# Queries and keys of a convolution layer made in four row groups at once

**Profiler page.** The page is one execution under the profiler, slowest core; times in us unless marked ns, Lnnn a source line. Parts: engine busy times, 40 slices in busy tenths (PEclk is TensorE's granted clock), DMA queues, the critical chain, the costliest instruction groups (busy, mean ns, idle before and its releaser), DMA issues. The chain is left out here.

```text
span 5544.8 us, 59652 instructions
## 1 busy us (share of the span) xinstructions
PE 5079.1 (92%) x20391; PEld 2308.6 (42%) x20391; DVE 3857.8 (70%) x7259; ACT 2123.5 (38%) x3395; POOL 1278.8 (23%) x1066
## 2 busy tenths in 40 slices
PE   6999999999314899999999998699999999999999
PEld 2333333333113444444444444255555554444444
DVE  3766676666687899999999997056666664045656
ACT  2333333333000666666666665133333332331111
POOL 0000000000000011111111111488788771700000
PEclk9999999999656999999999999799999999999999
DMA  4243342210000343343344333222122211226765
GB/s 192 94 168 144 130 179 98 112 57 20 13 0 31 87 115 111 109 122 115 108 116 120 113 111 83 82 56 53 52 56 52 56 50 56 59 64 224 225 221 186
DMA packets 345454, 560.29 MB, mean 101 GB/s; under 512 B 95920, under 2 KB 170644, under 8 KB 344504
## 3 DMA queue, kind: packets, MB, share of 16 engines
q1 hardware_dynamic: 232880, 286.30, 17.4%
q0 software_dynamic: 77696, 200.59, 10.8%
q10 hardware_dynamic: 34568, 69.49, 3.5%
HBM read 308.37 MB, written 247.66 MB: 100 GB/s over the span
## 5 line engine op out<-in xcount | busy, mean ns | idle before, releaser
L2220 PE MATMUL tail_k_h<-tail_X,tail_w 128*128 128x512 f32 x2048 | 913.9, 599 | 19.8 <-DMA tail_T<-t2F 12.7
L1889 POOL DMA_INDIRECT tail_G<-table,tail_src_i x512 | 795.9, 1555 | 208.1 <-issue 154.2
L2331 ACT ACTIVATE tail_H<-tail_k_h,tail_b 128x512 f32<-128x512 f32 x512 | 349.4, 687 | 894.1 <-PE tail_k_h L2220 893.9
L2231 PE MATMUL tail_k_o<-tail_H,tail_w 128*128 128x512 f32 x1472 | 646.7, 592 | 0.0
L1950 DVE TENSOR_TENSOR tail_hot<-tail_lanes,tail_digits 128x16384 bf16<-128x16384 bf16 x48 | 417.3, 8694 | 260.1 <-PE tail_k_counts L2208 258.4
L2220 PEld LDWEIGHTS tail_k_h<-tail_X,tail_w 128*128 128x128 f32 x2048 | 385.6, 191 | 495.2 <-issue 467.3
L414 PE MATMUL conv_pH<-conv_Y,conv_ffn 128*128 128x512 f32 x1024 | 498.1, 616 | 5.0 <-DVE conv_Y L330 2.8
L2231 PEld LDWEIGHTS tail_k_o<-tail_H,tail_w 128*128 128x128 f32 x1472 | 279.7, 190 | 352.1 <-issue 352.1
L562 ACT ACTIVATE conv_H<-conv_pH,conv_ffn_b 128x512 f32<-128x512 f32 x256 | 175.9, 687 | 460.4 <-PE conv_pH L414 460.4
L2322 ACT ACTIVATE tail_YS<-tail_k_o,tail_b_c 128x512 f32<-128x512 f32 x184 | 126.5, 688 | 505.2 <-PE tail_k_o L2231 505.2
L414 PEld LDWEIGHTS conv_pH<-conv_Y,conv_ffn 128*128 128x128 f32 x1024 | 179.4, 190 | 299.3 <-issue 215.9
(11 more groups left out here) (401 smaller groups left out, 8467.0 us busy)
## 6 DMA issues: line engine op xcount, KB each, us to landing
running<-conv_nothing POOLq DMA_DIRECT2D x32, 3072.0 KB, 21.4
ssm_CB<-cumT SPq DMA_DIRECT2D x128, 512.0 KB, 5.0
early<-tail_YS ACTq DMA_DIRECT2D x92, 512.0 KB
tail_YE<-early SPq DMA_DIRECT2D x23, 2048.0 KB, 16.9
ssm_EB<-ecumT SPq DMA_DIRECT2D x224, 128.0 KB, 3.9
tail_ge<-gates SPq DMA_DIRECT2D x23, 1024.0 KB, 9.0
conv_X<-x POOLq DMA_DIRECT2D x16, 1024.0 KB
t<-conv_X SPq DMA_DIRECT2D x16, 1024.0 KB, 4.0
```

The costliest lines, as they stand in the source:

```text
L1889: pool.indirect_dma_start(G[u][:, c, :], None, D["table"], bass.IndirectOffsetOnAxis(ap=src_i[u][:, c:c + 1], axis=0), bounds_check=M - 1, ...
L2220: mm = pe.matmul(k_h[m % 3][:, :], w1[:, x, k, f * P:(f + 1) * P], X[j % 2][:, k, :], start=(k == 0), stop=(k == CH - 1))
L2231: mm = pe.matmul(k_o[o][:, :], w2[:, x, f, o * P:(o + 1) * P], H[x % 2][:, f, :], start=(f == 0), stop=(f == FT - 1))
L2331: act.activation(H[x % 2][:, f, :], k_h[m % 3][:, :], ACT.Gelu, bias=b1[:, x, f:f + 1]).then_inc(M_["gelu_in"], 1)
```

**Old kernel.**

| | before |
|---|---|
| device time, median of 3 | 5552.59 us (5551.75 to 5554.05) |
| the profiled execution | 5546.57 us |
| its span | 5544.8 us |
| TensorE matmuls (PE) busy | 5079.1 us, 92% of the span |
| VectorE (DVE) busy | 3857.8 us, 70% |
| ScalarE (ACT) busy | 2123.5 us, 38% |
| GpSimd (POOL) busy | 1278.8 us, 23% |

**Task.**

```python
xn = group_norm(x)                      # 32 groups of 8 channels
s = sigmoid(fc2 @ relu(fc1 @ mean(xn)))
xg = xn * s                             # gate of each channel
attn_part, rest = xg[:, :32], xg[:, 32:]
qkv = conv1x1(attn_part, qkv_w, qkv_b)  # 32 channels -> 16 + 16 + 32
q, k, v = qkv[:, :16], qkv[:, 16:32], qkv[:, 32:]
attn = softmax(q.T @ k * 16 ** -0.5)    # 1024 x 1024 for each image
out = conv1x1(v @ attn.T, proj_w, proj_b)
y = concatenate([out, rest])
x = x + ffn2 @ relu(ffn1 @ y + b1) + b2 # 256 -> 1024 -> 256
```

**Modification.** Before, queries (slot 0) and keys (slot 1) are made from rows 0 to 31 of Y, each in two products of 32 rows, 128 columns of weights and 512 pixels. After, all four products stand in slot 0, each in a row group of its own and with a PSUM bank of its own. For that, ScalarE writes a new tile Y4 from the first 32 channels of X in four activations ahead of Y: the halves of the pixels in row groups 0 and 1, and the same again in 2 and 3. The weights stand in the four row groups accordingly. The queries' and keys' product now waits for Y4, and the wait for Y moves to the values' product in slot 5. ScalarE's extraction of queries and keys stays in slots 0 and 1.

```diff
-        wqk = sb("wqk", [SC, 8 * SC])
+        wqk, Y4 = sb("wqk", [P, P]), sb("Y4", [P, HALF])
...
             def attend(b, s):
-                if s in (0, 1):
-                    pe.wait_ge(y_done, b + 1)
+                if s == 0:
+                    pe.wait_ge(y4_done, b + 1)
                     if b >= 1:
                         pe.wait_ge(y0_done, 2 * b)
-                    for j in range(2):
-                        mm = pe.matmul(pA[:, s * HW + j * HALF:s * HW + (j + 1) * HALF], wqk[:, s * P:(s + 1) * P], Y[b % 3][0:SC, 0, j * HALF:(j + 1) * HALF], start=True, stop=True)
+                    for g in range(4):
+                        rows = slice(g * SC, (g + 1) * SC)
+                        mm = pe.matmul(pA[:, g * HALF:(g + 1) * HALF], wqk[rows, :], Y4[rows, :], start=True, stop=True)
                     mm.then_inc(qk_done, 1)
                 if s == 5:
                     pe.wait_ge(ex_done, b + 1)
+                    pe.wait_ge(y_done, b + 1)
...
                 if part == 3:
                     act.wait_ge(scale_done, b + 1)
+                    if b >= 1:
+                        act.wait_ge(qk_done, b)
+                    for g in range(4):
+                        ins = act.activation(Y4[g * SC:(g + 1) * SC, :], X[b % 3][0:SC, 0, g % 2 * HALF:(g % 2 + 1) * HALF], ACT.Identity, bias=shift[0:SC, 0:1], scale=scale[0:SC, 0:1])
+                    ins.then_inc(y4_done, 1)
...
             def attend(b, s):
                 if s in (0, 1):
-                    act.wait_ge(qk_done, 2 * b + s + 1)
+                    act.wait_ge(qk_done, b + 1)
```

More of the change, by code:

```diff
@@ L155, in phase_conv @@
         fc1_done, f1_done, fc2_done, ex_done = sem("fc1_done"), sem("f1_done"), sem("fc2_done"), sem("ex_done")
-        y_done, qk_done, qk_in, v_done, vT_in = sem("y_done"), sem("qk_done"), sem("qk_in"), sem("v_done"), sem("vT_in")
+        y_done, y4_done, qk_done, qk_in, v_done, vT_in = sem("y_done"), sem("y4_done"), sem("qk_done"), sem("qk_in"), sem("v_done"), sem("vT_in")
         s_done, max_done, maxT_done, maxT_in, nmax_in = sem("s_done"), sem("max_done"), sem("maxT_done"), sem("maxT_in"), sem("nmax_in")
@@ L2435 @@
         fc2=np.asarray(L0_conv_fc2_w).T, fc2_b=vector_tiles(L0_conv_fc2_b),
-        wqk=np.concatenate([twice(qkv[:AD].T)] * 2 + [twice(qkv[AD:2 * AD].T)] * 2, 1), wv=qkv[2 * AD:].T,
+        wqk=np.concatenate([np.concatenate([twice(part.T)] * 2, 1) for part in (qkv[:AD], qkv[AD:2 * AD]) for _ in range(2)], 0), wv=qkv[2 * AD:].T,
         bqk=np.concatenate([twice(qkv_b[None, :AD])] * 2 + [twice(np.append(qkv_b[AD:2 * AD], np.float32(1))[None])] * 2, 1).reshape(2, P).T, bv=on_all(qkv_b[2 * AD:]),
```

**Estimate beforehand.** The prediction took TensorE as the limit in the changed stage: 2.7 us saved in each of 16 images makes 43 us, plus a microsecond or two in the first, giving 5509 us, range 5499 to 5528 us.

**Effect.** The edit hardly moved the run time (-0.43%).

The changed kernel takes 5528.28 us (median of 6 runs, 5520.81 to 5533.02) against 5552.17 us before (6 runs, 5550.26 to 5554.05). The ratio is 0.9957 with a 95% interval of 0.9944 to 0.9969: it is faster by 24 us, a little over half of the 44 us that were forecast, and the time lies just above the forecast range, which ended at 5528 us.

The account below looks back on a forecast made before the run.

Parts of the forecast that it names:

- What TensorE saves: Queries' and keys' products: two groups of 1.91 us become about 1.1 us, gaining 2.7 us per image, 43 us in 16.
- The microsecond or two more that were expected of the first image: Queries' and keys' products of the first image: extra gain because its records run at the low clock, up to 1217 ns.
- ScalarE's new work hidden: Four added ScalarE activations, 0.6 to 0.7 us each, 2.6 us together, fit in 5.29 us idle before the next relu.
- the distance from score products to that wait isn't changed, so I hold it unlikely: At TensorE's wait for the maxima's DMA: unchanged distance makes waiting out the gained 2.7 us unlikely; slower by over 0.2%: 0.03.
- the dismissed case: TensorE waits the gained 2.7 us for the maxima's DMA, then low clock costs 1.5 us in 16 images: 5576 us.

**Why the prediction was half right.**

The forecast was 5509 us, 44 us less than before, by TensorE's saving of 2.7 us in each of 16 images; measured were 5528.28 us, 24 us less. The main cause of the difference is a DMA: the change moved the small transfers that TensorE waits for back into bulk transfers, and that cost 29 us in eight of the images.

**What TensorE saves: right.** The four products in four row groups and four banks take 1.07 us where the two groups took 3.82 us. In the six later images of the stage, which nothing disturbs, the period from store to store fell by 2.81 us, from 84.24 to 81.43 us in all but the last. With the disturbance taken out of both kernels, the change is worth 45.6 us (5542.49 against 5496.91), 39.3 us of it in the traces of fourteen images. The microsecond or two more that were expected of the first image did not come: its first score products start at 35.50 in place of 38.09 us, 2.6 us earlier. The Trainium skill, TensorEngine Tiling (Array Packing), under Key Properties, says that different tiles of the array can load weights and multiply in parallel; the trace agrees, with eight records in 1.14 us where four took 1.98.

**ScalarE's new work hidden: right, with its size too low.** The four activations were estimated at 2.6 us together and take 3.29 us, but the idle time that they use was 5.29 us, and in the undisturbed images nothing waits for them.

**The step that failed: "the distance from score products to that wait isn't changed, so I hold it unlikely".** The forecast had named what happened: TensorE waits for the DMA that writes the scores' maxima into the queries, and then runs at the low clock. It dismissed this by looking at the wrong distance. The one from the score products to the products that wait is TensorE's own, and is unchanged (26.2 us in both traces, the wait taken off). The one that counts runs from the store of an earlier image to the maxima: GpSimd's zero fills of tables of a later stage, three of 3 MB for each image, are issued once that store has landed, and the DMA engines are busy with them and with the loads ahead of them for some 28 us (in one image from 536.94 to about 565 us). The saved 2.8 us lie within this distance, which fell from 29.90 to 27.09 us. The maxima's four DMAs of 4 KB went out 2.0 to 6.5 us ahead of the fills' end before, and go out 5.0 to 8.0 us ahead of it now, while TensorE is ready for them 4.74 us after the first goes out. The sign stood in the trace of before: five of the eight images had such a wait already, of 1.29 to 3.00 us, and the forecast took up the longest of them alone.

**The main cause of the missing gain, and its size.** In the eight images with these fills TensorE's waits for the maxima rose from 8.9 to 23.7 us, and the time at the low clock behind them from 3.6 to 18.0 us. Together that is 29 us, more than the 22.5 us that the same eight images save (8 times 2.81): they became 6.7 us longer, and the gain in the profiled execution came from the six undisturbed images (16.9 us), the first ones (5.1 us) and the last (1.7 us). The fills were shown to be the cause from both sides. With the fills held until the maxima had landed, and nothing else altered, the changed kernel took 5496.91 us, none of these images had a wait, and each took 81.43 us or less. With four fills for an image in place of three, the kernel before, whose TensorE and ScalarE do nothing new, took 5592.13 us, with waits of about 5 us in the six images concerned.

**What the low clock costs** was mis-sized in the dismissed case too. It counted 1.5 us in each of 16 images, from one place where four records took 3.45 us in place of 1.98. What came were 18.0 us in eight images, 2.2 us in each, as more than one group behind a longer wait runs at the lower of the two levels (1.2 in place of 2.4 GHz): behind a wait of 3.77 us the granted clock was 0.55, 0.50 and 0.80 in three stretches of together 9.2 us. One image took 7.1 us too long with a wait of 3.9 us in it.

**What stays open.** The medians differ by 24 us and the two profiled executions by 16 us; how long the waits were in other executions isn't in any trace. And with the fills held, the changed kernel's later stages took 14 us longer in the profile than without, for a reason that isn't known, and the 45.6 us between the two kernels with held fills include whatever their first images and later stages differ by.

**What to carry to other kernels.**

Before a saving is counted in full, ask what is started by an event ahead of it: bulk transfers issued at a fixed point of the loop are a clock of their own, and work that is moved forward against them can land among them. A small DMA on the critical path should not share its time with a bulk transfer that nobody is waiting for; one wait that orders the two (here: the fill behind the maxima) gave 31 us, more than the change itself. And a wait that only some images show, as the 3.00 us did here, is worth a look at what those images have and the others don't, before the sum is made.

**What the runs showed of the hardware.**

Four DMAs of 4 KB, issued by SyncE, took 9.7 to 10.2 us from the first issue to the products that read them while GpSimd's fills, four of 3 MB, kept the 16 DMA engines at 1.02 to 1.03 and 413 to 417 GB/s; with the engines nearly idle (0.03 to 0.04) they were through within 4.74 us. The issuing itself was slowed as well: the four took 2.68 us on SyncE's queue undisturbed, and 4.91 us beside the fills. The Trainium skill, DMA: Bandwidth & Descriptors, under Issuing engines are not separate DMA queues, says that transfers begun by ScalarE, SyncE or GpSimd run on the same 16 DMA engines and interleave; the traces agree: with four fills for an image, the products that read the maxima started at 603.37 us, while the engines were full until 604.

When TensorE had waited 1.32 to 1.76 us for the maxima, the four records of the feed-forward part behind the products that read them took 1.98 us, as they do undisturbed (behind one wait of 1.29 us they took 3.32 us). After waits of 2.22 to 2.27 us the same four took 3.12 to 3.41 us, after 3.00 us 3.45 us, and after 3.76 to 5.35 us they took 3.78 us, at a granted clock of 0.50 where it was read. So the waits cost nearly twice their length where they were long: 7.1 us for 3.9 us of waiting.

An activation of 32 partitions by 512 elements took 0.81 us, more than a relu of 128 by 512 out of PSUM (0.69 us) in the same stage.
